# A graph network on one core: the last of every 64 tiles of source rows is fetched by SyncE row by row, and the first block's rescaling runs on ScalarE

## The diff under test

SyncE fetches every 64th tile of the first phase row by row from x_ext, 32 rows behind the loads of each of the four groups of a pair of iterations; ScalarE copies the finished tile into its place. All engines' loops of the first phase go by pairs of iterations. The two rescaling instructions on the accumulators move from VectorE to ScalarE, and so does the instruction that forms one minus the first one-hot column. `src_rows` gains 128 indices at its end, which are loaded and not used.

```diff
@@ -363,11 +371,30 @@
             e_flat = edge_t.rearrange("f (k e) -> (f k) e", k=PART // DE)
             p_flat = e_parts.rearrange("(s f) (k e) -> (f k) s e", s=3, k=PART // DE)
-            def load0(i, first):
+            row_regs = [sp.alloc_register(f"row{k}") for k in range(RG)]
+
+            def ext_rows(j, slot):
+                if slot == 0:
+                    sp.wait_ge(s_rowi0, held(sp, j * 16 + 16))
+                    hold_waits(sp, s_past[4])
+                    if not isinstance(j, int) or j > 0:
+                        sp.wait_ge(s_rowc, j)
+                        hold_waits(sp, s_past[4])
+                    else:
+                        sp.wait_ge(s_xe, 32)
+                for k in range(slot * (PART // 4), (slot + 1) * (PART // 4), RG):
+                    at = load_rows(sp, row_regs, row_idx, k)
+                    for m in range(RG):
+                        sp.dma_start(rows_x[k + m:k + m + 1, :], x_ext[ds(at[m], 1), :]).then_inc(s_rowx0, 16)
+
+            def load0(i, j, odd, first):
                 for b in range(2):
                     if not first:
-                        sp.wait_ge(s_rows0[b], i * (16 * K))
+                        if b == 0:
+                            sp.wait_ge(s_rows0[b], i * (16 * K))
+                        else:
+                            sp.wait_ge(s_rows0[b], j * ROWS_0 + odd * 16 * K)
                     sp.dma_start(idx[:, b, :], src_cols[:, ds((i * 2 + b) * K, K)]).then_inc(s_idx[b], 16)
                     if not first:
@@ -399,7 +432,11 @@
             for h, (lo, hi) in enumerate(((0, NH), (NH, NB))):
                 sp.wait_ge(s_el, h + 1)
                 sp.dma_start(table[:, lo:hi, :], xe[:, lo:hi, :]).then_inc(s_xe, 16)
-            iterations(sp, ITERS, load0)
+            def pair0(j, first):
+                load0(held(sp, j * 2), j, 0, first)
+                load0(held(sp, j * 2 + 1), j, 1, False)
+            iterations(sp, PAIRS, pair0)
+            sp.wait_ge(s_rowi0, 16 * (PAIRS + 1))
             for b in range(2):
                 store_parts(ITERS - 1, b)
@@ -495,17 +530,21 @@
                         dest[:, b, t, :], None, table,
                         IndirectOffsetOnAxis(ap=idx[:, b, t:t + 1], axis=0)).then_inc(s, 16)
-            def gather0(i, first):
+            def gather0(i, odd, first):
                 for b in range(2):
                     pool.wait_ge(s_idx[b], i * 16 + 16)
                     if not first:
                         pool.wait_ge(s_wf, i * 2 + (b - 1))
                     hold_waits(pool, s_past[0])
-                    gather(rows0, x_ext, b, 0, K, s_rows0[b])
+                    gather(rows0, x_ext, b, 0, K - odd * b, s_rows0[b])
             pool.wait_ge(s_iota, 2)
             pool.wait_ge(s_xe, 32)
-            iterations(pool, ITERS, gather0)
+
+            def pair0(j, first):
+                gather0(held(pool, j * 2), 0, first)
+                gather0(held(pool, j * 2 + 1), 1, False)
+            iterations(pool, PAIRS, pair0)
             def node(n):
                 last = isinstance(n, int) and n == LAYERS
@@ -577,7 +616,9 @@
                         act.wait_ge(s_er, base16 + (p - 1))
                     if k == 0:
-                        nc.scalar.copy(first_hot[:, c % 2:c % 2 + 1], t_bank(p)[:, 0:1]).then_inc(s_fh, 1)
+                        nc.scalar.copy(first_hot[:, c % 2:c % 2 + 1], t_bank(p)[:, 0:1])
+                        nc.scalar.activation(same_b[:, c % 2:c % 2 + 1], t_bank(p)[:, 0:1], ACT.Copy, bias=1.0, scale=-1.0
+                                             ).then_inc(s_fh, 1)
                     nc.scalar.copy(hot_t[:, p % 2, :, :].rearrange("p a b -> p (a b)"), t_bank(p)
                                    ).then_inc(s_tc0, 1)
@@ -595,12 +636,22 @@
                 nc.scalar.copy(wparts[:, c % 2, 0, :, 0], w_col[:, c % 2, :])
                 nc.scalar.copy(wparts[:, c % 2, 0, :, 1:D + 1], weighted).then_inc(s_whi, 1)
+            own = [act.alloc_register("own_block")]
+
+            def rescale(i, b, first):
+                blk = load_blocks(act, own, block_row, (i * 2 + b) * K, 1)[0]
+                act.wait_ge(s_rcol, i * 2 + (b + 1))
+                if not (first and b == 0):
+                    act.wait_ge(s_acc0, i * 32 + K * b)
+                for a in (agg0[:, ds(blk, 1), :], agg1[:, ds(blk, 1), :]):
+                    nc.scalar.activation(a, a, ACT.Copy, scale=resc_b[:, b:b + 1]).then_inc(s_resca, 1)
+
             def mid0(i2, c):
                 act.wait_ge(s_wrest, i2 + (c + 1))
                 nc.scalar.copy(wparts[:, c % 2, 1, :, 0], w_col[:, c % 2, :])
                 nc.scalar.copy(wparts[:, c % 2, 1, :, 1:D + 1], weighted).then_inc(s_wmid, 1)
-            def iter0(i, first):
+            def iter0(i, j, odd, first):
                 i16, i2 = held(act, i * 16), held(act, i * 2)
                 for b in range(2):
@@ -619,11 +670,22 @@
                     act.wait_ge(s_diff, i2 + (b + 1))
                     nc.scalar.activation(resc[:, 1:2], resc[:, 0:1], ACT.Exp).then_inc(s_resc, 1)
                     copy_pairs(i16, b + 1, 4, 8)
+                    rescale(i, b, first)
+                    if odd and b == 0:
+                        act.wait_ge(s_wf, i * 2)
+                        hold_waits(act, s_past[3])
+                        act.wait_ge(s_rowx0, j * (16 * PART) + 16 * PART)
+                        hold_waits(act, s_past[3])
+                        nc.scalar.copy(rows0[:, 1, K - 1, :], rows_x[:, :]).then_inc(s_rowc, 1)
                     hi0(i2, b)
             windows(0, 0)
             copy_pairs(0, 0, 0, 8)
-            iterations(act, ITERS, iter0)
+
+            def pair0(j, first):
+                iter0(held(act, j * 2), j, 0, first)
+                iter0(held(act, j * 2 + 1), j, 1, False)
+            iterations(act, PAIRS, pair0)
             mid0(2 * ITERS, -1)
             for b in range(2):
                 act.wait_ge(s_eout[b], 16 * ITERS)
@@ -1139,14 +1201,18 @@
                     ch.mark(v.tensor_scalar(same[:, :], same[:, :], 2 * BIG, -BIG, ALU.mult, ALU.add))
                     dve.wait_ge(s_fh, i2 + (b + 1))
-                    ch.mark(v.tensor_scalar(resc_col[:, :], first_hot[:, b:b + 1], -1.0, 1.0, ALU.mult, ALU.add))
                     if prev:
                         edge_lo(i2, b - 1)
                     dve.wait_ge(s_ehi, i2 + (b + 1))
                     v.tensor_tensor(e_rest[:, b, :], e_in[:, b, :], e_out[:, b, 0, :], ALU.subtract
                                     ).then_inc(s_erest, 1)
-                    dve.wait_ge(s_rows0[b], i * (16 * K) + 16 * K)
+                    if b == 0:
+                        dve.wait_ge(s_rows0[b], i * (16 * K) + 16 * K)
+                    else:
+                        dve.wait_ge(s_rows0[b], j * ROWS_0 + (ROWS_0 if odd else 16 * K))
+                        if odd:
+                            dve.wait_ge(s_rowc, j + 1)
                     dve.wait_ge(s_er, i16 + (8 * b + 8))
                     ch.link(v.tensor_reduce(ere[:, :], misc(b)["er"], AX.X, ALU.add))
                     ch.link(v.tensor_tensor(ere[:, :], ere[:, :], rows0[:, b, :, D + 1], ALU.add))
@@ -1155,6 +1221,9 @@
                     if prev:
                         part_rest(i2, b - 1)
                         blocks = load_blocks(dve, regs, block_row, (i * 2 + b - 1) * K, K)
+
+                    if prev:
+                        dve.wait_ge(s_resca, held(dve, i * 4) + 2 * b)
                     def fill(k):
@@ -1209,26 +1278,25 @@
                     dve.wait_ge(s_wt, i2 + (b + 1))
                     ch.mark(v.tensor_copy(w_col[:, b, :], misc(b)["w_t"]))
-                    ch.link(v.scalar_tensor_tensor(resc_col[:, :], misc(b)["resc"], first_hot[:, b:b + 1],
-                                                   resc_col[:, :], ALU.mult, ALU.add))
+                    v.scalar_tensor_tensor(resc_b[:, b:b + 1], misc(b)["resc"], first_hot[:, b:b + 1],
+                                           same_b[:, b:b + 1], ALU.mult, ALU.add).then_inc(s_rcol, 1)
                     v.tensor_tensor(weighted, rows0[:, b, :, 1:D + 1],
                                     misc(b)["w_t"].unsqueeze(2).to_broadcast([PART, K, D]), ALU.mult
                                     ).then_inc(s_wf, 1)
-
-                    blk = load_blocks(dve, regs, block_row, (i * 2 + b) * K, 1)[0]
-                    if prev:
-                        dve.wait_ge(s_acc0, i32 + K * b)
-                    for a in (agg0[:, ds(blk, 1), :], agg1[:, ds(blk, 1), :]):
-                        ch.mark(v.tensor_scalar(a, a, resc_col[:, :], None, ALU.mult))
                 assert ch.n == CH0, ch.n
             ch = Chain(dve, s_pro, pro.n)
             ch.link(v.tensor_copy(relc[:, 0, :], rel[:, 0:K]))
             one_hots0(0, 0, K)
-            iterations(dve, ITERS, iter0)
+
+            def pair0(j, first):
+                iter0(held(dve, j * 2), j, 0, first)
```

(31 more changed lines are left out.)

## The computation

```python
# x: 12500 nodes x 64; src, dst: 212500 edges sorted by dst; edge_attr: 212500 x 16
# layer 0, attention
el = x @ attn_l;  er = x @ attn_r
e  = leaky_relu(el[src] + er[dst], 0.2)
m  = segment_max(e, dst);  ex = exp(e - m[dst])
a  = ex / segment_sum(ex, dst)[dst]
x  = layernorm(x + elu(segment_sum(x[src] * a[:, None], dst)))
# then three message layers, and a last residual and layernorm
y = x
for l in range(3):
    m_in = concat([y[dst], y[src], edge_attr], axis=1)
    agg  = segment_sum(relu(m_in @ msg_w[l] + msg_b[l]), dst)
    y    = relu(concat([y, agg], axis=1) @ upd_w[l] + upd_b[l])
out = layernorm(x + y)
```

## Baseline

| what | value |
| --- | --- |
| time, median of 3 runs | 8793.14 us (8787.71 to 8801.26) |
| the profiled execution's own time, its span | 8785.42 us, 8783.6 us |
| GpSimd busy | 6361.2 us (72%), 6736 instructions |
| VectorE busy | 6351.2 us (72%) |
| TensorE busy (matmul) | 5151.4 us (59%) |
| ScalarE busy | 3196.3 us (36%) |
| first phase's gathers (rows_raw from x_ext) | 1664, busy 1588.9 us, idle before them 585.1 us |
| later phases' gathers (rows_raw from q_table) | 4914, busy 4671.2 us, idle before them 1532.5 us |
| chain of work that ended last | GpSimd 64%, issue 23%, VectorE 6%, DMA 3% |

### One profiled run, no edit

How to read it: one execution, slowest core, us unless ns; L and a number is a source line. 1 busy time by engine, 2 the same in 40 slices (tenths; PEclk the granted TensorE clock), 3 DMA queues, 4 the chain that set the end, 5 groups by cost and what they waited for, 6 DMA issues and landing times.

```text
span 8783.6 us, 335898 instructions
## 1 busy us (share of the span) xinstructions
PE 5151.4 (59%) x103450; PEld 4728.9 (54%) x103450; DVE 6351.2 (72%) x24753; ACT 3196.3 (36%) x7590; POOL 6361.2 (72%) x6736
## 2 busy tenths in 40 slices
PE   3555555555466666666666666666666666666665
PEld 2444444444465656556555556556555566556654
DVE  7777777777776767766767677776766677767776
ACT  3444444444433333333343333333333333333333
POOL 5777777776477777777757777777766777777773
PEclk8666666666688887887888888888888887888888
DMA  4222222222111111111111111111111111111111
GB/s 70 43 44 44 43 44 43 44 44 40 47 38 38 39 38 38 38 38 38 37 41 38 38 38 38 38 38 39 38 35 42 38 38 38 38 38 38 38 38 49
DMA packets 442984, 356.12 MB, mean 41 GB/s; under 512 B 261723, under 2 KB 320841, under 8 KB 441963
## 3 DMA queue, kind: packets, MB, share of 16 engines
q0 software_dynamic: 210496, 217.67, 12.4%
q1 hardware_dynamic: 167323, 67.50, 3.1%
q10 hardware_dynamic: 64272, 63.32, 2.8%
HBM read 307.96 MB, written 40.00 MB: 40 GB/s over the span
## 4 chain that ended last, share of the span: by engine, by line
POOL 64%; issue 23%; DVE 6%; DMA 3%; PE 1%; ACTq 1%; ACT 1%; POOLq 1%; DVEq 0%; SPq 0%
POOL rows_raw L494 64%; DMA rows_raw<-x_ext,idx 2%; DVE shared L1119 1%; ACTq L1503 1%; DVE ps L1113 1%; DMA rows_raw<-q_table,idx 1%; DMA idx<-in_src_cols 1%; PE ps L828 0%; PE ps L914 0%; DVE shared L1097 0%; DVE p_rest L1313 0%; DVE p_raw L1108 0%; DVE p_raw L1315 0%; DVE p_raw L1311 0%; DVEq L1503 0%
## 5 line engine op out<-in xcount | busy, mean ns | idle before, releaser
L494 POOL DMA_INDIRECT rows_raw<-q_table,idx x4914 | 4671.2, 951 | 1532.5 <-issue 1496.7
L1013 PE MATMUL ps<-w_e,edge_f 128*128 128x64 bf16 x14976 | 1464.4, 214 | 2237.0 <-ACT hot_t L772 1935.5
L1410 DVE TENSOR_TENSOR agg_raw<-agg_raw,ps 128x128 f32 x4992 | 1401.1, 281 | 1143.6 <-PE ps L976 573.5
L1013 PEld LDWEIGHTS ps<-w_e,edge_f 128*128 128x128 bf16 x14976 | 932.2, 112 | 2338.8 <-ACT hot_t L772 2025.8
L494 POOL DMA_INDIRECT rows_raw<-x_ext,idx x1664 | 1588.9, 955 | 585.1 <-issue 530.4
L1017 PE MATMUL ps<-shared,hot_t 128*128 128x64 bf16 x29952 | 1903.4, 213 | 0.0
L976 PE MATMUL ps<-shared 128*128 128x64 bf16 x29952 | 1576.0, 211 | 144.3 <-DVE agg_raw L1410 126.9
L772 ACT COPY hot_t<-ps 128x512 bf16<-128x512 bf16 x2496 | 1378.1, 591 | 622.5 <-PE ps L992 423.2
L1017 PEld LDWEIGHTS ps<-shared,hot_t 128*128 128x128 bf16 x29952 | 1540.9, 112 | 0.0
L976 PEld LDWEIGHTS ps<-shared 128*128 128x128 bf16 x29952 | 1373.8, 111 | 212.3 <-DVE agg_raw L1410 206.8
L1399 DVE TENSOR_SCALAR shared<-iota,relc 128x256 bf16<-128x256 bf16 x5016 | 1446.6, 288 | 3.0
(11 more groups left out here) (175 smaller groups left out, 4996.8 us busy)
## 6 DMA issues: line engine op xcount, KB each, us to landing
rows_x<-q_table SPq DMA_DIRECT2D x9984, 0.2 KB
rows_raw<-q_table,idx POOLq DMA_INDIRECT x4914
edge_f<-e_parts ACTq DMA_DIRECT2D x309, 192.0 KB
rows_raw<-x_ext,idx POOLq DMA_INDIRECT x1664
e_parts<-x_t_raw SPq DMA_DIRECT2D x104, 192.0 KB, 2.1
x_t_raw<-in_edge_t SPq DMA_DIRECT2D x104, 128.0 KB
q_table<-shared SPq DMA_DIRECT2D x75, 128.0 KB, 2.0
idx<-in_src_cols ACTq DMA_DIRECT2D x309, 8.0 KB
```

Source lines behind the costliest of these rows:

```text
L494: nc.gpsimd.indirect_dma_start(dest[:, b, t, :], None, table, IndirectOffsetOnAxis(ap=idx[:, b, t:t + 1], axis=0)).then_inc(s, 16)
L1013: nc.tensor.matmul(o, edge_f[:, b, h * H + t, :], w_e3[:, s, :], start=(s == 0), stop=False)
L1410: v.tensor_tensor(a, a, agg_slot(tau)[:, :, 0:D], ALU.add).then_inc(s_acc, 1)
```

## A guess before measuring

GpSimd was taken to bound the first phase: 26 gathers fewer save 33 us, 8793 - 33 = 8760 us, plus 3 us for waits at the pair's end. Forecast 8763 us, 8745 to 8796 in 8 of 10 cases.

## Timing with the edit

The kernel needs nearly the same time, 0.24% more.

The changed kernel takes 8807.66 us (median of 13 runs, 8802.3 to 8815.5) where the kernel before takes 8787.71 us (13 runs beside it): ratio 1.0024, 95% interval 1.0018 to 1.0031. It is slower by about 20 us, just over 0.2%. The profiled execution has a span of 8813.5 us, 29.9 us more than before; it is the longest of the 13, so the profile shows some 10 us more of a loss than the medians do.

A forecast was written before the change was run, and what follows sets the result against it.

The forecast's parts named there:

- GpSimd sets the time, and 26 gathers fewer are 33 us: First phase: GpSimd's gathers bound the time at 1.276 us each; removing 26 of 1664 saves 33 us.
- The rescaling on ScalarE hides: First phase: two rescaling instructions (0.31 us for the one shown) precede a ScalarE copy VectorE needs only next group.
- SyncE's work is 16.2 us of rows and 2.3 us of the rest, 18.5 us a group, with 1.6 us to spare: First phase, SyncE: 32 rows at 0.505 us plus other work, 18.5 us, fit in GpSimd's 20.1 us a group.
- Indices are issued 7 us before GpSimd wants them: First phase, SyncE's index loads: still issued some 7 us before GpSimd wants them, an estimate.
- The last rows land about when ScalarE is free to copy them: End of a pair, ScalarE's tile copy: a wait of 1 or 2 us is covered by VectorE's 2.1 us.
- The way to a slower kernel: First phase, SyncE: rows cost 0.6 us each, 21.5 us a group, GpSimd waits, about 8910 us; slower had 0.14.

## Review

### Why the prediction was wrong

8763 us were forecast, in a range of 8745 to 8796 us and with 0.72 for a faster kernel; it takes 8808 us and is slower than before by 0.24%.

The main cause: SyncE has become what bounds the first phase. That its work would fit under GpSimd's period is the step that failed. Its own work for a pair of iterations is 81.8 us (measured in a kernel where its index loads came earlier and its queue never waited), while GpSimd, left alone, needs 79.6 us for its 63 gathers (measured in a kernel with half of the row DMAs, which leaves out the right source rows for every second of these edges and took 8735 us, 57 us less than before). Before the change a pair took 81.7 us, set by GpSimd. So the amount of SyncE's work alone ate nearly the whole gain: with the index loads early the kernel takes 8784 us against 8793 before, a difference that isn't clear of noise. There the last rows of a tile come up to 5.0 us late for ScalarE, its cast comes late for VectorE, and VectorE frees GpSimd's buffer late, by 2.2 us a pair; 81.8 - 2.2 = 79.6 us. The order did the rest: the index loads stand behind a burst of 32 rows, and the one behind the loop's turn comes late, so that GpSimd waited 58.5 us for indices in 1200 us, up to 4.8 us at a time. VectorE then gets its rows late, and SyncE has to wait for VectorE's split edge features, 13.8 us in 1200. That is the step from 81.8 to 83.1 us a pair, and from 8784 to 8808 us.

Point by point:

- **GpSimd sets the time, and 26 gathers fewer are 33 us.** Right for the kernel before, and for a kernel in which SyncE has room. There the gain was even 57 us: some 24 us more because gaps of about 2 us ahead of one in every 112 gathers shrank. These weren't in the sum. Why they shrank is open; turning GpSimd's loop half as often isn't the reason, since that alone took 8790.2 us against 8792.4.
- **The rescaling on ScalarE hides.** Right: moved alone it gave a ratio of 0.9994 (0.9985 to 1.0004). In the kernel with the row fetches it may even help: with the rescaling back on VectorE that took 8830 us, though the intervals of the two overlap.
- **SyncE's work is 16.2 us of rows and 2.3 us of the rest, 18.5 us a group, with 1.6 us to spare.** This is the step that failed. A pair was to cost SyncE 4 x 18.5 = 74 us, and costs it 81.8. Two terms are short. First, a group without any wait takes 19.6 us (in the timeline from one index load to the next, 1003.36 to 1022.92 us), 1.1 us more, 4.4 us a pair. The price of a row had been read from bursts, and a burst in the profile begins with its first DMA: the load of 16 row numbers into registers ahead of it, 1.34 us and 0.36 us of register operations in a gap of 2.1 us, isn't in it. The loads inside a burst are. In a message layer only one of eight stands ahead of the burst of 128 rows, here one of two, so 32 rows take 2.1 + 15.05 = 17.1 us and not 16.2. Second, the turn of SyncE's loop was left out: 3.4 us from the last load of a pair to the first of the next, against 0.5 us where the loop is left. With every second turn taken out and all DMAs kept, the kernel with the early index loads went from 8784 to 8756 us. 4 x 19.6 + 3.4 = 81.8 us.
- **Indices are issued 7 us before GpSimd wants them.** Fell with the step before it. It held only for a SyncE that waits once a group; one without waits slides back until the others wait for it, here GpSimd once a pair by 2.6 to 4.9 us.
- **The last rows land about when ScalarE is free to copy them.** Right: the last row was issued at 1043.09 us, the copy stood at 1045.15 us directly behind the rescaling, and ScalarE waited for these rows 2.4 us of 1200. With the index loads early this wait became 59.7 us, and SyncE's work reached GpSimd through it.
- **The way to a slower kernel.** Its mechanism, SyncE over 20.4 us a group and GpSimd waiting for indices, is what happened. Its reason, 0.6 us a row, is not: 32 rows took 15.05 us, 0.47 us each with the register load between them, and its price of 8910 us was 102 us too high. With a margin of only 1.6 us in 20, it deserved more than the 0.14 it was given.

Of the two short terms, the sum could have been seen in the trace of before, timeline of SyncE in a message layer:

```profile
2973.39 65.11 SPq L453 DMA_DIRECT2D rows_x<-q_table  x128
3038.69 0.23 SPq L464 DMA_DIRECT2D row_idx<-in_src_rows  x1
3052.56 65.00 SPq L453 DMA_DIRECT2D rows_x<-q_table  x128
```

Between the end of one burst and the next lay 14.1 us (3038.50 to 3052.56 us). Of such a gap 9.0 us on average were a wait (135.7 us in 15 waits, 3000 to 4200 us), so 5 us of SyncE's time stood outside each burst.

### What to carry to other kernels

When work is moved to an engine that is idle by its waits, add up everything in its instruction stream that the move brings, register loads ahead of a burst and the turn of its loop included; what the profile shows as busy or as one burst is a lower bound. Take the period of the whole loop less its waits, not the length of a burst. Compare it with the bound's period after the change, and distrust a margin as small as the 8% here: the work came out 11% above its sum (81.8 against 74 us). And where one queue carries both a long burst and a small load that another engine waits for, put the small load as early as its buffer allows: here that gave 24 us with the same DMAs, some 3 us of them from a turn of the loop less. And a gap that the profile puts to issue can be a wait: compare its end with the end of the instruction that frees the buffer.

### What the runs showed of the hardware that was not expected

- A load of 16 registers from on-chip memory on SyncE takes 1.34 us (1.23 to 1.57, between 1000 and 1100 us of the changed kernel), and one DMA with an address from a register 0.41 us from issue to issue (16 rows in 6.47 us), of which 0.225 us is shown as the DMA instruction.
- A turn of SyncE's loop costs 2.9 us over going straight on with a body of some 128 such DMAs (3.38 against 0.46 us), and 2.6 us with twice that body (3.13 against 0.53 us).
- GpSimd's stream of 128-row gathers has a gap of 1.8 to 2.8 us once in 112 gathers in the first phase of the kernel before (600 to 1800 us). It stays with the rescaling moved and with the loop turned half as often. In the five kernels in which every 64th gather is missing, no such gap is over 1.3 us; the longer ones there are waits for indices or end 0.8 us after the VectorE product that frees the buffer.
